# Second-bank attention scores issued behind the first part of the slot's projections

### Which function is being tuned?

```python
q, k, v = x @ wq.T, x @ wk.T, x @ wv.T           # 32 heads, 8 key/value heads, 128 wide; rotary on q, k
scores  = q @ k^T / sqrt(128), causal
allowed = causal & (keys in the 8 chunks of 16 with the largest maximum | first 128 | last 128)
attn    = softmax(where(allowed, scores, NEG)) @ v
x = layernorm(x + attn @ wo.T)
# 64 experts of rank 16: gates = softmax of the top 16 of x @ Wr.T
x = layernorm(x + 2 * sum_k gate_k * B_k (A_k x))
```

### What was edited?

`pe_scores` takes one bank at a time. The first bank's scores stay at the head of the slot; where a slot has a second bank, its scores are issued after the first part of the projections and before the attention output.

```diff
-def pe_scores(te, t, s, n):
+def pe_scores(te, t, s, n, a):
+
     i, h = _unit(n), n // NUNIT
     q = t.Q[h % 3][:, i * 128:(i + 1) * 128]
     kk = t.K[(h // 4) % 2]
-    if n % NUNIT == 0:
+    if n % NUNIT == 0 and a == 0:
         te.wait_ge(s["rope_ok"], Q_READY[h])
-    for a, width in enumerate(_halves(i)):
+    for width in _halves(i)[a:a + 1]:
         k = HALF[n] + a
...
         if n < NSTEP:
-            pe_scores(te, t, s, n)
+            pe_scores(te, t, s, n, 0)
         for m in range(FEED[n][0]):
             next(feed)
         for m in range(PART_FEED[n][0]):
             next(part)
+        if n < NSTEP and len(_halves(_unit(n))) == 2:
+            pe_scores(te, t, s, n, 1)
         if 3 <= n < NSTEP + 3:
             pe_output(te, t, s, n - 3)
```

### Where does the old version spend its time?

One profiled execution on the slowest core, in us unless ns is written; L12 is line 12 of the kernel. 1 busy time (PEld: TensorE's weight loads), 2 busy tenths in 40 slices (PEclk: granted clock), 3 DMA queues, 4 the chain that ended last, 5 costly groups with the idle time before them and its releaser, 6 DMA issues.

```text
span 2219.4 us, 42363 instructions; the slowest of 8 cores (2170.1 to 2219.4 us)
## 1 busy us (share of the span) xinstructions
PE 1935.6 (87%) x14136; PEld 1099.4 (50%) x14368; DVE 1168.0 (53%) x2269; ACT 639.5 (29%) x920; POOL 636.0 (29%) x1073
## 2 busy tenths in 40 slices
PE   3888889999999999999999981779999998877995
PEld 2444744754754844745745741434444443433442
DVE  0126777777777777777677772640000004453385
ACT  0113333333333333333333331320000004555132
POOL 4004444445354354454354441231111100000000
PEclk9999999999999999999999995889999999988998
DMA  9977779789688797787887779879999954861353
GB/s 167 170 122 97 109 114 127 115 119 128 110 126 115 114 131 115 118 127 116 119 120 114 118 101 79 190 147 158 136 137 135 165 102 133 309 261 75 146 234 152
DMA packets 424181, 303.41 MB, mean 137 GB/s; under 512 B 377248, under 2 KB 384416, under 8 KB 413216
## 3 DMA queue, kind: packets, MB, share of 16 engines
q1 hardware_dynamic: 386352, 182.71, 39.4%
q0 software_dynamic: 37616, 117.98, 39.3%
HBM read 297.99 MB, written 53.48 MB: 158 GB/s over the span
## 4 chain that ended last, share of the span: by engine, by line
PE 50%; DVE 18%; issue 12%; DMA 9%; ACT 8%; DVEq 1%; SPq 1%; POOL 1%; ACTq 0%; another core or an unknown queue 0%; POOLq 0%
PE pb L511 15%; DVE Cm L648 8%; PE pp L397 8%; ACT E L829 6%; PE pb L573 5%; PE pp L406 4%; DMA PT<-E 3%; PE pS L451 3%; DVE E L678 3%; PE po L472 3%; PE ph L551 2%; PE pp L401 2%; PE ps L367 2%; DVE pp L633 2%; DMA X<-xk 2%
## 5 line engine op out<-in xcount | busy, mean ns | idle before, releaser
L829 ACT ACTIVATE E<-pS,ngm 128x1024 bf16<-128x1024 f32 (+3 forms) x384 | 333.1, 898 | 823.4 <-DVE ngm L656 761.6
L406 PE MATMUL pp<-X,wb 128*128 128x512 bf16 x1920 | 461.6, 380 | 3.6 <-DMA wb<-wall 3.4
L678 DVE TENSOR_TENSOR E<-E,M 128x1024 bf16<-128x1024 bf16 (+1 forms) x320 | 302.8, 970 | 252.0 <-ACT E L829 251.9
L648 DVE TENSOR_REDUCE Cm<-pS 128x64 f32<-128x1024 f32 (+3 forms) x384 | 355.9, 950 | 32.2 <-PE pS L454 29.3
L511 PE MATMUL pb<-wo,OTr 128*128 128x512 bf16 x1537 | 341.8, 382 | 18.5 <-DMA wo<-wop 13.0
L406 PEld LDWEIGHTS pp<-X,wb 128*128 128x128 bf16 x1920 | 176.9, 97 | 179.2 <-issue 5.6
L511 PEld LDWEIGHTS pb<-wo,OTr 128*128 128x128 bf16 x1568 | 153.8, 98 | 206.2 <-issue 26.1
L451 PE MATMUL pS<-K,Q 128*128 128x512 bf16 (+1 forms) x534 | 162.8, 363 | 88.2 <-ACT E L829 80.1
L472 PE MATMUL po<-V,PT 128*128 128x129 bf16 x2304 | 180.9, 223 | 52.7 <-DMA PT<-E 34.3
L397 PE MATMUL pp<-wb,X 128*128 128x128 bf16 x3584 | 220.1, 219 | 0.3
L973 POOL TENSOR_TENSOR wm<-trib,M 128x128 bf16<-128x128 bf16 x224 | 87.7, 392 | 457.8 <-DVE M L660 457.5
(11 more groups left out here) (108 smaller groups left out, 1942.7 us busy)
## 6 DMA issues: line engine op xcount, KB each, us to landing
wb<-wall POOLq DMA_DIRECT2D x172, 256.0 KB, 5.0
wo<-wop POOLq DMA_DIRECT2D x32, 1024.0 KB, 32.5
X<-xk POOLq DMA_DIRECT2D x32, 512.0 KB, 77.3
xz<-xo SPq DMA_DIRECT2D x8, 2048.0 KB, 8.1
x1scr<-xz SPq DMA_DIRECT2D x6, 2048.0 KB, 11.6
Y<-x1scr SPq DMA_DIRECT2D x6, 2048.0 KB, 12.0
y<-Y SPq DMA_DIRECT2D x6, 2048.0 KB, 6.4
abscr<-ap POOLq DMA_DIRECT2D x32, 256.0 KB, 38.5
```

The lines of the kernel that those rows point to most:

```text
L406: ins = te.matmul(bank[:], wq[:, at * 128:(at + 1) * 128], _own(t, x, ch), start=(ch == 0), stop=(ch == 31))
L648: v.tensor_reduce(t.Cm[:, a * 64:a * 64 + width // 16], t.pS[(HALF[n] + a) % 2][:, 0:width].rearrange("p (c k) -> p c k", k=16), AX.X, ALU ...
L678: v.tensor_tensor(part, part, t.M01[:, kt0 * 8:(kt0 + nt) * 8].to_broadcast([128, nt * 8, 16]), ALU.mult).then_inc(s["p_ok"], 1)
L829: sc.activation(t.E[k % 4][:, 0:width], t.pS[k % 2][:, 0:width], AF.Exp, bias=t.ngm[n % 2][:, 0:1], scale=SCALE).then_inc(s["exp_ok"], 1)
```

### How long did it take before?

| | |
|---|---|
| median of three runs | 2207.2 us |
| profiled execution, own time | 2220.97 us |
| span of the slowest core in it (core 0) | 2219.4 us |
| spans of the other cores | 2170.1 to 2188.7 us |
| TensorE matmul busy | 1935.6 us (87%) |
| VectorE busy | 1168.0 us (53%) |
| ScalarE busy | 639.5 us (29%) |
| GpSimd busy | 636.0 us (29%) |

### Did it help?

Slower: a run takes 1.6% more time than it did.

In five runs of each, the changed kernel took 2253.4 us in the median (2242.37 to 2353.08) against 2214.51 us (2205.28 to 2219.59). The ratio is 1.0158, 95% interval 1.0107 to 1.0208: slower by about 35 us.

A forecast was written before the change was run, and what follows sets the result against it. TensorE and VectorE were taken to share the limit, about 40 us a head. About 1.9 us a head given back was used up by a new 2 us wait; 17 us added gave 2224 us, 8 times in 10 within 2194 to 2262.

The forecast's parts named there:

- the wait at the second bank would go: At large slots' second-bank scores, projections replace TensorE's wait for the small slot's exponential, giving back about 1.9 us a head.
- an equal wait would appear at the small slot's scores: At the small slot's scores, later release of the first bank makes TensorE wait about 0.5 us per large slot, 2 us a head.
- TensorE's loop and VectorE's hinder each other: In the attention, where a rotary step delays VectorE: 0.6 us a head added over 29 heads, 17 us.
- The other side named in the forecast: Projections behind the second bank cover the new chain; only VectorE's 6.3 us waiting limits gain: near 2183 us; faster 0.17.

### Why was the prediction right in direction and mechanism, and short in one term?

**Main cause.** The change made the kernel slower, 2214.5 to 2253.4 us in the median (ratio 1.0158, 1.0107 to 1.0208), because the exponential of the first bank needs the maximum over both banks. A large slot's scores fill two PSUM banks, and a small slot's scores go into the first of them once its exponential has been taken out. Scoring the second bank behind a part of the projections (in the unit 5 slots compared 2.65 us after the first bank's scores, not 0.49) delays that exponential by 0.95 us and the next small slot's scores by 0.79. Over the stretch with projections this made 48 us, 1.7 us a head. With the exponential made free of the second bank (first bank's maximum subtracted) the same order of work took 0.9833 of the time before, and the old order 0.983: the order then costs nothing that the runs resolve. With only a third of the projections ahead of the second bank the kernel took 2207.5 us, ratio 0.9974 (0.9926 to 1.0023); with all of them and the attention output ahead of it, 1.028 (1.0192 to 1.0367).

**That the wait at the second bank would go: right.** Before, TensorE stood there up to 1.4 us for the exponential of the small slot, 2.0 us a head on core 7. After, the projections fill that time, and in twenty heads it did not stand there at all.

**That an equal wait would appear at the small slot's scores: right in place, a little small.** It was put at about 0.5 us per large slot, 2 us a head. In the same 300 us on core 7 TensorE waited for exponentials 14.0 us in 16 places before, at second banks, and 19.0 us in 28 after, at small slots. By head (7.5 heads in 300 us before, 7.2 after) that is 1.9 and 2.6 us.

**That TensorE's loop and VectorE's hinder each other by 0.6 us a head, 17 us in all: this term was mis-sized.** It was a lump, and the whole forecast loss. The head grew from 40.0 to 41.7 us, and the stretch with projections by 48 us in the mean of the eight cores. The better count goes by VectorE: its work per head did not change, so what it waits more is the added time. On core 7 it waited for scores 6.5 us in 300 before and 18.4 after, 0.9 and 2.6 us a head: plus 1.7, all of the growth. Its wait for exponentials hardly gave anything back (51.8 us in 300 and 47.2, 6.9 and 6.6 us a head). The forecast had added up TensorE's waits and left VectorE's new pause at the second bank to the lump. Of the growth, TensorE's longer wait shows 0.7 us a head, and all of its idle time 0.9 (16.7 us in 300 before, 22.4 after); the rest lies in time that the profile counts as busy for the same matmuls, and was not followed further.

**Why the slowest core rose less than the stretch.** In the two profiled runs the fastest core's span rose by 56 us (2170.1 to 2226.3), the slowest by 25 (2219.4 to 2244.7). The slowest core before, core 0, lost time late, in the attention after the projections, to one transposing DMA that TensorE waited 29.5 us for. The total, count and longest of that wait from 1320 to 1480 us, core 0 before:

```profile
PE po L472 <- DMA PT<-E: 30.7, 2, 29.5
```

On core 7 after, in the corresponding stretch from 1370 to 1530 us:

```profile
PE po L473 <- DMA PT<-E: 11.7, 5, 4.9
```

Which core meets such a wait is not fixed: in the profiled run with a third of the projections ahead, cores 3 and 7 met one, of 28.9 and 25.3 us. In twelve runs of the kernel before the slowest core was on average 37 us behind the fastest, in three of the changed kernel 25 us. Why that lessened was not tried. It also hides gains: with a third of the projections ahead, the stretch took 1137 us in the mean of the eight cores, not 1143, and the time is the same as before within its interval. So the predicted 2224 us was short for two reasons that pull apart: the stretch lost 48 us, not 17, and the slowest core, by which the time is told, lost about 35.

**The other side named in the forecast,** that the projections behind the second bank would cover the new chain and give about 2183 us, did not come in this form. In the unit 5 slot after the change the second bank's scores ended at about 808.8 and the next ones started at 811.74, 2.9 us later, while output and projections between filled all but 0.62 us. Cut the chain, by subtracting the first bank's maximum alone, and that wait nearly goes (3.1 us in 300).

**A rule that bears on it.** The Trainium skill, "PSUM — Partial Sum Buffer", section "Engine vs sequencer instructions", says that the queues of ScalarE and VectorE are strict FIFO. The trace agrees as far as it goes: in the unit 5 slot after the change VectorE stood 1.08 us at the second bank's reduction and did no other work in that time.

### What carries over to other kernels?

Before moving work into a gap of one engine, follow what hangs on the piece that is put back: here a maximum over both banks, and through it the release of the first bank. Where two engines both limit the pace, count the new wait on each of them; the one whose busy time per step stays the same (here VectorE) gives the price directly, as long as its other waits do not shrink. Do not fill a gap with more work than it is long. Here it was up to 1.4 us: a third of the projections, 0.8 us in a unit 5 slot, cost nothing, and all of them, 2.3 us, cost 1.6%; amounts between were not tried. To move more, first cut the dependence.

### What did the runs show that was not expected?

The forecast did not look at the maximum itself. Subtracting that of the first bank alone cut the time by 1.7% in either order, though it adds an instruction to VectorE in every large slot (0.23 us in a unit 5 slot). VectorE's wait for exponentials fell from 51.8 us in 300 to 20.0 in the changed order and 20.2 in the order of before (core 7), as the exponential of the first bank ran beside the reduction of the second. Of the 37 us that the time fell, 17 to 22 lie in the stretch with projections (1143 us in the mean of the eight cores, then 1126 and 1121); for the rest, the slowest core was about 22 us behind the fastest in these two kernels, not 37, and why was not tried.
